# The first attention of a three-stage block: q tiles averaged as they come, input weights split in later gaps

**Trace summary.** One profiled execution on the slowest core, in us unless ns is written; L12 is line 12 of the kernel. 1 busy time (PEld: TensorE's weight loads), 2 busy tenths in 40 slices (PEclk: granted clock), 3 DMA queues, 4 the chain that ended last, 5 costly groups with the idle time before them and its releaser, 6 DMA issues.

```text
span 545.1 us, 8592 instructions
## 1 busy us (share of the span) xinstructions
PE 490.4 (90%) x3204; PEld 354.2 (65%) x3204; DVE 421.5 (77%) x789; ACT 217.2 (40%) x348; POOL 121.8 (22%) x124
## 2 busy tenths in 40 slices
PE   0557996999799999999999999999999938999997
PEld 0544774666578666667766676876667825777775
DVE  3878868799787479987757988767998769878642
ACT  0236651331562322264422237242233529665640
POOL 5140008003001612200180400027211130021220
PEclk9796998999899999999999999999999978999999
DMA  8997004000010200001020001014466142022112
GB/s 342 409 373 307 1 0 156 1 1 0 0 59 0 98 0 1 1 20 40 19 77 0 0 0 38 19 64 187 174 227 254 43 154 81 26 93 76 58 49 86
DMA packets 16370, 48.19 MB, mean 88 GB/s; under 512 B 1232, under 2 KB 1232, under 8 KB 14544
## 3 DMA queue, kind: packets, MB, share of 16 engines
q1 hardware_dynamic: 16336, 47.73, 23.3%
HBM read 39.34 MB, written 8.39 MB: 88 GB/s over the span
## 4 chain that ended last, share of the span: by engine, by line
PE 64%; DVE 18%; issue 8%; SPq 3%; DMA 3%; ACT 2%; POOL 1%; DVEq 0%; POOLq 0%; ACTq 0%
PE bank L435 10%; PE bank L437 9%; PE bank L436 9%; PE bank L740 6%; PE bank L741 6%; PE bank L743 6%; DMA route_w<-in_switch_w 3%; SPq L461 2%; PE bank L612 2%; PE bank L704 2%; DVE kt L1442 2%; PE bank L594 2%; PE bank L707 2%; PE bank L712 2%; PE bank L563 2%
## 5 line engine op out<-in xcount | busy, mean ns | idle before, releaser
L740 PE MATMUL bank<-xh,win_hi 128*128 128x512 f32 x256 | 113.8, 445 | 5.3 <-DVE qn L1419 5.3
L741 PE MATMUL bank<-xl,win_hi 128*128 128x512 f32 x256 | 101.5, 397 | 0.0
L743 PE MATMUL bank<-xbf,win_lo 128*128 128x512 bf16 x256 | 69.9, 386 | 0.0
L1131 POOL TENSOR_TENSOR xa<-xa,tables 128x512 f32<-128x512 f32 x28 | 38.4, 1393 | 134.6 <-DVE xnw L1320 71.4
L740 PEld LDWEIGHTS bank<-xh,win_hi 128*128 128x128 f32 x256 | 48.9, 191 | 21.8 <-DVE qn L1419 5.8
L741 PEld LDWEIGHTS bank<-xl,win_hi 128*128 128x128 f32 x256 | 48.8, 191 | 10.3
L1142 POOL TENSOR_TENSOR rs<-ms,neg_half 128x16 f32<-128x16 f32 x16 | 46.8, 2950 | 29.5 <-DVE ms L1414 29.5
L435 PE MATMUL bank<-w_hi,z_hi 128*128 128x512 f32 x124 | 50.1, 404 | 0.0
L437 PE MATMUL bank<-w_hi,z_lo 128*128 128x512 f32 x124 | 48.5, 391 | 0.0
L436 PE MATMUL bank<-w_lo,z_hi 128*128 128x512 f32 x124 | 48.5, 391 | 0.0
L1136 POOL TENSOR_TENSOR rstd<-mv,neg_half 128x1 f32<-128x1 f32 x16 | 9.6, 598 | 163.6 <-DVE mv L1384 163.6
(11 more groups left out here) (213 smaller groups left out, 1060.7 us busy)
## 6 DMA issues: line engine op xcount, KB each, us to landing
route_w<-in_switch_w SPq DMA_DIRECT2D x14, 512.0 KB, 13.8
route_w<-in_switch_w SPq DMA_DIRECT2D x5, 1024.0 KB, 4.5
xa<-in_x SPq DMA_DIRECT2D x4, 1024.0 KB, 5.1
route_w<-in_switch_w SPq DMA_DIRECT2D x2, 2048.0 KB, 15.4
out<-x SPq DMA_DIRECT2D x16, 256.0 KB, 2.0
raw_y<-in_w_in SPq DMA_DIRECT2D x3, 1024.0 KB, 9.9
x_dram<-x1p SPq DMA_DIRECT2D x12, 256.0 KB, 2.0
xa<-x_dram SPq DMA_DIRECT2D x3, 1024.0 KB, 5.8
```

The lines of the kernel that those rows point to most:

```text
L740: pe.matmul(bank[:], win_hi[:, c, r, k, :], xh[:, k, :], start=(k == 0), stop=False)
L741: pe.matmul(bank[:], win_hi[:, c, r, k, :], xl[:, k, :], start=False, stop=False)
L743: mm = pe.matmul(bank[:], win_lo[:, c, r, k, :], xbf[:, k, :], start=False, stop=(k == KC - 1))
L1131: pool.tensor_tensor(ap, ap, b3_half, ALU.add).then_inc(s_xb, 1)
```

**Timings so far.**

| what | value |
|---|---|
| time, median of 3 (lowest to highest) | 547.78 us (547.44 to 548.34) |
| profiled execution: time, span | 546.82 us, 545.1 us |
| PE busy | 490.4 us, 90% |
| DVE (VectorE) busy | 421.5 us, 77% |
| ACT (ScalarE) busy | 217.2 us, 40% |
| POOL (GpSimd) busy | 121.8 us, 22% |
| chain that ended last | PE 64%, DVE 18%, issue 8%, DMA 3%, ACT 2%, POOL 1% |

**Task.**

```python
x = L0_attn_x                                    # (4, 512, 512)
x = x + 0.5 * ffn(layernorm(x))                  # routed experts, then @ w3.T + b3
x = x + attn(layernorm(x))
x = x + 0.5 * ffn(layernorm(x))

def attn(x, w_in, w_out):                        # 16 heads of 32
    q, k, v, a, g = split(x @ w_in.T, 5)
    q = q * rsqrt(mean(q * q, -1) + eps)         # per head
    k = tanh(k)
    a = clip(sigmoid(a + 2.0), 0.6, 0.9995)
    u = k * v
    # in chunks of 64 steps, state carried on:
    prefix = cumprod(a)
    states = prefix * (state + cumsum(u / max(prefix, 1e-6)))
    y = sigmoid(g) * (q * states) + (1 - sigmoid(g)) * v
    return y @ w_out.T
```

**Patch.** ScalarE squares q tiles 0 and 1 between and right behind its copies of the transposed input (`t2_out`), the other two behind the table load, and rounds piece 3 behind role A's sigmoid of group 0. VectorE splits piece 1 behind the second tile's `t2_lo`, averages q tile 0 behind the third's, and splits piece 3 within group 0, piece 4 behind group 1 and the output weights behind group 2. Piece 4 has a buffer of its own, and its load follows the other four.

```diff
+        raw_o = sb("raw_o", [P, PART])
...
-        raw = [raw_q[:], raw_y[:, 0, :], raw_y[:, 1, :], raw_x[:], raw_y[:, 1, :]]
+        raw = [raw_q[:], raw_y[:, 0, :], raw_y[:, 1, :], raw_x[:], raw_o[:]]
...                                      # block.sync
-            for i in range(WIN_PARTS - 1):
+            for i in range(WIN_PARTS):
                 sp.dma_start(raw[i], w_in[i]).then_inc(s_raw[i], 16)
             sp.wait_ge(s_x0, 3)
             sp.wait_ge(s_rn, normed(3))
             sp.dma_start(wo_raw[:], w_out).then_inc(s_wor, 16)
-            sp.wait_ge(s_wlo, 3)
-            sp.dma_start(raw[KC], w_in[KC]).then_inc(s_raw[KC], 16)
...                                      # block.scalar
-            def t2_out(b):
+            def t2_out(b, between=lambda t: None):
                 for t in range(NT):
...
                     act.activation(xbf[:, :, cols], src, ACT.Copy).then_inc(s_t2a, 1)
+                    between(t)
...
-            def group(b, c):
+            def group(b, c, after_a=lambda c: None):
...
                 act.activation(decay[:], src, ACT.Sigmoid, bias=two[:]).then_inc(s_ina, 1)
+                after_a(c)
...
-            t2_out(0)
+            t2_out(0, lambda t: q_square(0, t - HID) if t >= HID else None)
             load_table(ACT.Sigmoid)
-            split_in(3)
+            for t in range(HID, NT):
+                q_square(0, t)
...
-            attention(0, weights)
+            for c in range(KC):
+                group(0, c, lambda c: split_in(3) if c == 0 else None)
+                weights(c)
...                                      # block.vector, w3_norm
                     norm1(f, t)
+                    if first:
+                        split_in(1)
                     for u in range(2 if first else 1, NT):
                         t2_lo(f, u)
+                        if first and u == 2:
+                            q_mean(0, 0)
...
             def attention(b, before, gap=lambda c: None, between=lambda t: None):
                 for t in range(NT):
-                    q_mean(b, t)
+                    if t >= 1 or not is_first(b):
+                        q_mean(b, t)
...
-            split_in(1)
             own.do(ve.memset(starts[:], 0.0))
...
                 def before(c):
-                    if weights and c == 0:
+                    if weights and c == 1:
                         split_in(4)
-                    if weights and c == 1:
+                    if weights and c == 2:
                         ve.wait_ge(s_woh, 1)
                         ve.tensor_tensor(wo_lo[:], wo_raw[:], wo_hi[:], ALU.subtract).then_inc(s_wol, 1)
...
-                attention(b, before, between=lambda t: split_in(t + 1) if weights and t in (1, 2) else None)
+                attention(b, before, gap=lambda c: split_in(3) if weights and c == 0 else None,
+                          between=lambda t: split_in(2) if weights and t == 2 else None)
```

**Outcome.** The kernel now needs 1.6% less time.

The changed kernel takes 538.83 us (median of 4 runs, 538.22 to 540.86); the kernel before took 548.06 us beside it. The ratio is 0.9838, with a 95% interval of 0.9809 to 0.9867: 9.2 us by the medians, 1.6% faster by the ratio. All ratios here are taken over all executions and so differ a little from the quotient of two medians.

A forecast was written before the change was run, and what follows sets the result against it. TensorE was taken to bound the first attention's start, then VectorE. TensorE gains 5.3 + 2.7 = 8.0 us, VectorE's product 6.8; with a 6.8 to 9 us shift, 547.8 - 7.8 = 540.0 us, range 537.0 to 543.3.

The forecast's parts named there:

- The stand of TensorE: First attention, third input bank of group 0: TensorE's 5.26 us wait for the third normalised q tile goes, 5.3 us gained.
- One reason that the prediction gave: First attention: the third q tile is late also because VectorE has further 2.28 us splits between the means.
- the 7.8 us of the sum: Gain taken off 547.8 us, within the 6.8 to 9 us shift forecast at the next stage's transposes at 141.48 us.
- The clock: Behind TensorE's stand, 90 to 100 us: 5.5 us of work at about half speed costs 2.7 us, which is gained.
- later rows unchanged: Rows after the first: they take the same time as before, so only the earlier shift counts.
- The way to the other side: TensorE's fourth group: splits behind groups 1 and 2 come too late, gain lost, 549 us; chance of slower 0.03.
- The buffer: Weight piece 4's load: the extra buffer sends it early, where DMA is free; no gain counted.

**Why the prediction was right.**

**The stand of TensorE.** In the kernel before TensorE stands idle for 5.3 us, because the bank that it wants holds the third q tile, which isn't scaled yet. The prediction said that this tile would be scaled by 86.7 us, just before TensorE asks for it at 87.4, so that the stand goes. It was scaled from 86.22 to 86.91 us, and the stand is gone. This is the main cause of the 9.2 us: GpSimd's square roots began at 76.6 us instead of 82.5 and ran almost without a gap. It takes both halves of the change. With only the squares, the first mean and the first split early, the kernel took 542.84 us, TensorE stood 1.7 us, because the second and third root started while VectorE was splitting and took 4.88 and 3.62 us instead of 2.91 and 3.40; with only the splits late it took 545.27 us, with a stand of 4.8 us. With all of the change but the first weight split put back behind the low parts it took 542.57 us: the first root was early, but GpSimd then idled 3.1 us for the second mean. One reason that the prediction gave did not hold: it also blamed the splits between the later means for the late tile. In the kernel before, the four roots ran without a break from 82.52 us, so none waited for a mean, and with those splits moved but the roots as late as before, the tile was scaled at 91.75 us instead of 91.94.

**VectorE.** The product of k and v was forecast at about 92.1 us and came at 91.89; the next stage's second transposes were to be 6.8 to 9 us earlier and came at 133.69 instead of 141.48, 7.8 us. That is the 7.8 us of the sum. VectorE has the same work from the product on, and it sets the pace, which carries 7.0 us over. The other 0.8 us are nearly all a wait of 0.70 us for ScalarE's rounding of y, which the output weights' split now covers. The prediction had no term for it and took 7.8 from within its 6.8 to 9 without working it out; that the figure fits to a tenth is luck.

**The clock.** The prediction counted 8.0 us for TensorE, 5.3 of the stand and 2.7 of work at a lowered clock behind it. The granted clock over 90 to 100 us went from 0.66 to 1.00, from a mix of the two levels of 1.2 and 2.4 GHz to the upper alone. With useless matmuls in the stand of the kernel before, which left the third tile where it was, the work behind the stand came 2.5 us earlier: locally the term was sized about right. The Trainium skill says in "TensorE: Matmul & The Clock Gate", section "What's actually happening", that TensorE's clock is held at half until activity releases it. The trace agrees as far as it goes: 0.66 granted behind the stand, and 1.00 both where matmuls fill it and where it is gone. But with the useless matmuls the whole kernel was only 0.3 us faster (547.10 against 547.41 us, and 547.26 against 547.59), within the scatter: most of the lead was lost again in the second routing, after 430 us. That a local gain from the clock can be added to a kernel's time is therefore not shown here, and why it was lost is open. The changed kernel doesn't depend on it: there VectorE sets the pace behind the stand.

**What the sum left out.** The prediction had later rows unchanged and said 540.0 us; 538.83 were measured, within its range. In the profiles 1.5 us are won behind the transposes, because the clock over 140 to 150 us is 1.00 instead of 0.83, although the wait ahead of it is 2.7 us in both. That fall comes and goes: the kernel with only the squares, the first mean and the first split early had it, and so had that with the first weight split put back, while that with only the splits late hadn't. What decides it isn't shown, and nothing in the prediction forecast it, so these 1.5 us are luck. Some 0.7 us are given back in the end.

**The way to the other side.** The prediction's danger was that the splits behind groups 1 and 2 come too late for TensorE's fourth group. In the profile TensorE worked without a gap from 80 us to 127.8, past the end of that group, so they did not. Where piece 4 is split doesn't matter: behind group 0, in its old buffer, the kernel took 539.01 us. By the trace the output weights' split has a better place behind group 2, where it covers the 0.7 us in which VectorE waited for ScalarE; by the time (540.22 us with it back behind group 1) the two are not told apart.

**The buffer.** The buffer of its own for piece 4 was said to send a load early, and the sum gave it nothing. Alone in the kernel before it gave 547.39 against 547.82 us, ratio 0.9995 with 1 in its interval.

**What to carry to other kernels.**

Where a chain goes back and forth between engines (here ScalarE's square, VectorE's mean, GpSimd's root, VectorE's scaling), look at the slowest link's own queue: long operations that nobody awaits yet must not stand ahead of the small ones that feed it, the second as little as the first. Look also at what starts just before the slowest link does: a 2.28 us VectorE subtraction that started 0.17 us ahead of a GpSimd root made the root 2.0 us longer, and one that started while the root ran cost it nothing. Put the long ones in gaps ahead of the chain, or let them start when the link is already at work. And measure a gain from a raised clock on the whole kernel, since here 2.5 us of it were there locally and hardly any in the time.

**What was not expected of the hardware.**

While GpSimd added the bias (four operations, 6.06 us), VectorE's operations were stretched, not delayed: four normalisations took 3.85 us instead of 1.91, the difference of two SBUF tiles 1.77 instead of 0.68, and a clipping 1.49 instead of 0.42. With the additions moved behind the last y tile this 4.1 us went away, and with row 0 alone moved the kernel took 535.80 us. They stretch VectorE's operations in their new place too (one difference took 1.31 us instead of 0.69), but there TensorE waits for VectorE only 0.6 us at most. GpSimd itself hardly gained (5.65 instead of 6.06 us). The Trainium skill, in "SBUF — State Buffer", section "Who interferes with whom", says that VectorE and GpSimd share a pair of ports, and that the later one blocks where VectorE reads two SBUF tensors or uses both ports for one. The traces agree: the scan and the products behind GpSimd's last addition have their usual lengths again. The other way round, GpSimd's roots were the stretched ones where they started during a VectorE split, which reads two SBUF tensors: 4.88 us instead of 2.91 with nearly a whole split still to run. But a split that started during a root kept its 2.29 us (at 81.14 us in the changed kernel, with a root under way since 79.92), so a root doesn't hold VectorE up as an addition does; why is not shown. The traces also show that a profile books the blocked time as busy time, so that VectorE shows 9.93 of 10 us busy from 110 to 120 us, of which some 4 are the stretch.
